# Splitting three groups of matmuls of a graph kernel into two halves of 64 stationary columns

## The chip, the cores and the metric

One Trainium2 chip, of which the kernel uses one core. The time is the device time of one execution in microseconds (us). Of the kernel before, three runs are shown, and one more execution was profiled.

## The reference, cut to what matters

The input is a graph of 3125 nodes with 64 features each and 103125 directed edges. The edges come sorted by their target `dst`, and each has a source `src`, a type out of 16 and a weight. Four graph layers follow one another, each with a residual and a layer norm:

```python
x = layernorm(x + L0(x))   # segment_sum over dst of x[src] @ weight[type]
x = layernorm(x + L1(x))   # concat(mean of x[src] over dst, x) @ W.T + b
x = layernorm(x + L2(x))   # segment_sum of x[src] * edge_weight
x = layernorm(x + L3(x))   # four more such weighted sums; differences of them
                           # (F0, F1, F2), feats @ fc_w.T + bias, PReLU
```

## The kernel before, in words

The nodes lie in 25 chunks (`CH`) of 125 (`PC`), each chunk padded to 128 partitions. The kernel turns the graph into two dense matrices, one of edge weights and one of edge counts, which it builds once and stores in DRAM. Every later layer is then a dense product with one of them.

**The build, 58 to 975 us.** First TensorE multiplies x by the 16 relation matrices and the rows are stored in DRAM as `rel_rows`. Then 806 tiles of 128 edges are worked off, four tiles to a frame. There are two kinds of frames, and TensorE takes them in turn, eight of the first to seven of the second:

- *frames of sums* (`frame_sums`, line L1424): per tile one matmul in fp32 and one in bf16 that scatter weights and counts into a window of the matrices. VectorE makes the one-hot keys (L1017, L1020), ScalarE multiplies them by the weights (L742) and copies results out (L735, L736), and SyncE stores finished blocks of both matrices (L528).
- *frames of rows* (`frame_rows`, L1434): per tile one matmul that adds up the relation rows of the edges by target node, which is layer L0. Its stationary operand is `dsel` (128 edges by 128 nodes, one-hot, made by VectorE at L1033 or L1028), its moving operand `gathered` (128 edges by 65: 64 features and a one). The rows of `gathered` are fetched by GpSimd with one indirect DMA per tile (L647), 28 tiles to a block, in two halves of a buffer. After seven frames of rows the 128 by 65 sum in PSUM bank 6 or 7 goes through `block_out`, `block_turn` (L1408) and `block_add`.

An fp32 matmul of the program stands in the trace as two pairs of a weight load (PEld) and a matmul (PE).

**Between build and products, 975 to 1151 us.** All frames of sums are done, and 27 frames of rows are left (`rest`). TensorE turns the first 20 chunks of the new x (`x1_turned`, L1497), does two frames of rows, multiplies those chunks by the right half of W (`own`, L1502; stationary operand: 64 features by 128 nodes) and then works through the remaining 23 frames of rows, with 36 slices of the count matrix spread evenly between them (`slice_sums`, L1515: five matmuls per slice with 64 stationary columns, chunks with an even number to partitions 0 to 63 and odd ones to 64 to 127). A slice has 937.5 KB, those of the last group 312.5 KB; SyncE loads them (L559, L557) into a ring of five places, and issues a load only when the slice in its place has been used. The last frame of rows ends the sums of layer L0; block, norm and `x_ready` follow, then the last nine slices, with `own` for the last five chunks between them. Only after the last of these loads has been issued does SyncE go on to the weight matrix (L563, L571).

**The products, 1151 to 1519 us.** Five products with the weight matrix (`product`, L1591), each followed by `by_nodes` (L1543), which turns the result back to nodes. `by_nodes` already does for each chunk two matmuls of 64 stationary columns, to partitions 0 to 63 and 64 to 127.

**The dense layer, from 1519 us.** `fc_sums(bank)` (L1620) adds three products for each of up to eight chunks in one PSUM bank: features `ft0`, `y_t` and `ft1`, each 128 by 128 stationary, times `fc_t` (128 by 64). Between bank 0 and bank 1 TensorE turns three more groups of features (L1604), which wait for VectorE (L1274). VectorE then takes banks 0 and 1 (L1293) and does bias, PReLU, residual and norm of the first 16 chunks, then of the other nine.

Of the kernel before, what the change touches and what calls it, by code (L numbers as in the profile page):

```python
# [11 lines left out]
P = 128  # L12
N = 3125
E = 103125
F = 64
RELS = 16
EPS = 1e-5
D1 = F + 1
# [13 lines left out]
G = 4  # L32
# [82 lines left out]
def build(nc, x_in, src_in, dst_in, type_in, weight_in, rel_w, l1_w, l1_b, fc_w, fc_b, prelu_a, out):  # L115
    with ExitStack() as ctx:
        def sb(name, shape, dt=F32):
            return ctx.enter_context(nc.sbuf_tensor(name, shape, dt))
# [50 lines left out]
        wb_t = sb("wb_t", [F, F])  # L169
        fc_t = sb("fc_t", [P, 3, F])  # L170
# [20 lines left out]
        dsel = body.take([P, 2, G, P])  # L191
# [51 lines left out]
        gathered = body.take([P, 2, NT, D1])  # L243
# [22 lines left out]
        x1t = body.take([F, CH * P])  # L266
# [24 lines left out]
        ps = ctx.enter_context(nc.psum_tensor("ps", [P, 8, 512], F32))  # L291
# [121 lines left out]
        FC_BANKS = [2, 3, 0, 1]  # L413
# [890 lines left out]
        def _(pe):  # L1304
# [3 lines left out]
            for q in range(-(-PAIRS // 4)):  # L1308
                if q >= 2:
                    pe.wait_ge(xt_copied, q - 1)  # L1310
                for k in range(4 * q, min(4 * q + 4, PAIRS)):
                    n = min(2, CH - 2 * k)
                    last = pe.transpose(ps[0:n * F, 4 + q % 2, P * (k % 4):P * (k % 4) + P], x0[:, 2 * k:2 * k + n, :].rearrange(FLAT), ident[:, :])
# [114 lines left out]
            def frame_rows(i, half, k, f, b, landed_, tiles, last_one):  # L1428
                pe.wait_ge(dsel_ready, f + 2)
                pe.wait_ge(rows_landed[half][k], landed_)  # L1430
                if k == 0:
                    pe.wait_ge(rel_out, i + 1)
                for s in range(tiles):
                    last = pe.matmul(ps[:, 6 + half, 0:D1], dsel[:, b, s, :], gathered[:, half, G * k + s, :],  # L1434
                                     start=(k == 0 and s == 0), stop=(last_one and s == tiles - 1))
                last.then_inc(rel_done, 1)

            with pe.Fori(0, LOOPS) as it:
                for j in range(2 * SF):
                    half, k = j // SF, j % SF - 1  # L1440
                    frame_sums(2 * SF * it + j, j % 2, G)
                    if k >= 0:
                        i = 2 * it + half
                        if k == 2:
                            block_turn(i - 1)
                        frame_rows(i, half, k, KF * i + k, (KF * half + k) % 2, 16 * G * it + 16 * G, G, k == KF - 1)
            k = 0
            for j in range(NF - SUMS):
                f = SUMS + j
                frame_sums(f, f % 2, min(G, TILES - G * f))  # L1450
                for _ in range(AHEAD[j]):
                    if k == 2:
                        block_turn(MID - 2)
                    frame_rows(MID - 1, 0, k, ROWS + k, k % 2, 16 * G * LOOPS + 16 * G, G, k == KF - 1)
                    k += 1
# [5 lines left out]
            with pe.If(flag > 0):  # L1461
                pe.wait_ge(xcols_ready, 1)
                for k in range(2):
                    last = pe.matmul(ps[0:1, 5, P * k:P * k + P], counts[:, 1 + k:2 + k], ident[:, :], start=True, stop=True)
# [22 lines left out]
            def rows_of(b, k):  # L1487
                tiles = tiles_of(b, k)
                if b > MID and k == 2:
                    block_turn(b - 1)  # L1490
                frame_rows(b, b % 2, k, KF * b + k, (KF * b + k) % 2, 16 * G * (b // 2) + 16 * tiles, tiles, k == frames_of(b) - 1)
# [7 lines left out]

            def own(a, b, place):  # L1500
                for c in range(a, b):
                    last = pe.matmul(place(c), x1t[:, c * P:c * P + P], wb_t[:, :], start=True, stop=True)  # L1502
                last.then_inc(own_put, 1)

            def slice_sums(n):
# [19 lines left out]
            for b, k in rest[2:4]:  # L1525
                rows_of(b, k)
            pe.wait_ge(x1t_copied, FIRST_C // 4)
            own(0, FIRST_C, lambda c: ps[:, (2, 3, 5)[c // 8], F * (c % 8):F * (c % 8) + F])
            pe.wait_ge(y_end_set, 1)
            early = (CG - 1) * GROUPS  # L1530
# [19 lines left out]
            for n in range(early, len(FIRST_ORDER)):  # L1550
                p = n - early
                pe.wait_ge(sum_copied, p + 1)
                if p == 2:
                    pe.wait_ge(x1t_copied, -(-CH // 4))
                    own(FIRST_C, CH, lambda c: ps[:, 7, F * (c - FIRST_C):F * (c - FIRST_C) + F])
                if p == GROUPS - 2:
                    pe.wait_ge(own_read, 1)
                    pe.wait_ge(sum_copied, 2 + FIRST_GROUPS)
                    by_nodes(wa2_t[:, :], 0)
                slice_sums(n)  # L1560
# [54 lines left out]
            def fc_sums(bank):  # L1615
                chunks = range(8 * bank, min(8 * bank + 8, CH))
                for j in range(3):
                    for c in chunks:
                        x = (ft0[:, P * c:P * c + P], y_t[:, c * PC:c * PC + P], ft1[:, P * c:P * c + P])[j]
                        last = pe.matmul(ps[:, FC_BANKS[bank], F * (c % 8):F * (c % 8) + F], x, fc_t[:, (1, 0, 2)[j], :],  # L1620
                                         start=(j == 0 and c % 8 == 0), stop=(j == 2), skip_group_check=True)
                last.then_inc(fc_put, 1)

            pe.wait_ge(cur_ready, 11)
            pe.wait_ge(ft_copied, 11)
            fc_sums(0)
            pe.wait_ge(feats_ready, 6)
            for u in range(11, 14):
                turn(u)
            fc_sums(1)  # L1630
            pe.wait_ge(ft_copied, 14)
            fc_sums(2)
            fc_sums(3)

# [24 lines left out]
```

## Time and profile before

| | us |
|---|---|
| median of three runs | 1557.99 |
| lowest and highest | 1552.28 and 1560.1 |
| the profiled execution | 1554.94 |
| its span, first to last instruction | 1553.1 |

| engine | busy us | share of the span |
|---|---|---|
| PE (matmuls) | 1225.3 | 79% |
| PEld (weight loads) | 893.3 | 58% |
| VectorE (DVE) | 796.6 | 51% |
| ScalarE (ACT) | 780.4 | 50% |
| GpSimd (POOL) | 778.4 | 50% |

The shares are averages over stages with different limits. A line such as L1434 is a line of the kernel before; in the changed kernel the three places are at L1435, L1504 and L1623, since the lines move down by up to three.

### The profile page before, as it was taken

Reading aid. Unit: us, or ns where it says so; the run is one execution under the profiler, and the core shown is the slowest. Engines: PE = TensorE matmul, PEld = TensorE weight load, DVE = VectorE, ACT = ScalarE, POOL = GpSimd, SP = SyncE. Lnnn points to the kernel's source line nnn. Section 1 sums busy time; section 2 is a strip of 40 time slices with the busy share of each in tenths; the row PEclk is TensorE's granted clock in tenths of the full one; section 3 lists DMA queues with packets and bytes.
Section 4 is the critical chain, followed back from the end, with each engine's and each line's share of the span. In section 5 each row is a group of like instructions: output and inputs, shape, how many; then the busy total and the mean of one; then the engine's idle time right before and its main releaser. Section 6 shows DMA issues by size and latency. Waiting matters only on the chain.

```text
span 1553.1 us, 26572 instructions
## 1 busy us (share of the span) xinstructions
PE 1225.3 (79%) x7894; PEld 893.3 (58%) x7895; DVE 796.6 (51%) x2019; ACT 780.4 (50%) x1594; POOL 778.4 (50%) x842
## 2 busy tenths in 40 slices
PE   6577777777676777777777774798859999999995
PEld 3366666666665666666566663555425555545455
DVE  3786857777686867777686785222401100000115
ACT  4487968788786877878787884000000000000011
POOL 3377777777777777777777777774000000000000
PEclk9798989999999999999898997699879999999998
DMA  9339869787797979777786889799998989797960
GB/s 280 152 56 130 116 98 132 117 118 109 110 137 108 136 112 133 106 115 109 110 130 101 123 128 138 252 395 361 365 420 326 366 308 394 280 405 281 403 228 21
DMA packets 235669, 307.19 MB, mean 198 GB/s; under 512 B 189213, under 2 KB 192561, under 8 KB 235553
## 3 DMA queue, kind: packets, MB, share of 16 engines
q1 hardware_dynamic: 206473, 278.38, 69.6%
q0 software_dynamic: 26176, 26.63, 10.0%
q10 hardware_dynamic: 2904, 0.94, 0.4%
q14 instruction: 80, 0.66, 0.2%
q8 instruction: 36, 0.59, 0.1%
HBM read 211.95 MB, written 93.91 MB: 197 GB/s over the span
## 4 chain that ended last, share of the span: by engine, by line
PE 38%; POOL 25%; DMA 12%; issue 12%; DVE 5%; ACT 3%; SPq 3%; ACTq 1%; DVEq 1%; POOLq 0%
POOL body L647 25%; PE ps L1591 21%; DMA body<-rel_rows,body 6%; PE ps L1515 5%; PE ps L1424 4%; DMA body<-weights_t 3%; PE ps L1434 3%; ACT body L742 2%; DVE body L1020 2%; SPq L528 2%; PE ps L1322 1%; DMA counts_t_last<-body 1%; DMA counts_t<-body 1%; PE ps L1543 1%; SPq L563 1%
## 5 line engine op out<-in xcount | busy, mean ns | idle before, releaser
L647 POOL DMA_INDIRECT body<-rel_rows,body x806 | 766.2, 951 | 245.9 <-issue 238.0
L1424 PE MATMUL ps<-body 128*128 128x175 f32 (+5 forms) x2418 | 489.7, 357 | 166.4 <-ACT body L742 154.9
L1424 PEld LDWEIGHTS ps<-body 128*128 128x128 f32 (+1 forms) x2418 | 378.8, 172 | 244.4 <-issue 193.1
L742 ACT ACTIVATE body<-body 128x175 f32<-128x175 bf16 (+3 forms) x808 | 327.5, 477 | 109.8 <-DVE body L1020 84.6
L1591 PE MATMUL ps<-body 128*64 128x375 f32 (+1 forms) x2250 | 355.4, 462 | 27.9 <-DMA body<-weights_t 27.9
L1591 PEld LDWEIGHTS ps<-body 128*64 128x64 f32 x2250 | 187.6, 136 | 187.3 <-issue 116.2
L1434 PE MATMUL ps<-body 128*128 128x65 f32 x1612 | 221.8, 284 | 63.5 <-DMA body<-rel_rows,body 55.5
L1434 PEld LDWEIGHTS ps<-body 128*128 128x128 f32 x1612 | 210.5, 203 | 88.7 <-issue 66.9
L1020 DVE TENSOR_SCALAR body<-body 128x175 bf16<-128x175 f32 (+3 forms) x808 | 245.1, 364 | 0.6 <-issue 0.6
L735 ACT COPY body<-ps 128x950 f32 x203 | 197.4, 973 | 74.3 <-DVE body L998 73.1
L773 ACT COPY y_t<-ps 128x375 f32<-128x375 f32 (+1 forms) x45 | 20.2, 449 | 317.3 <-PE ps L1591 317.3
L997 DVE TENSOR_TENSOR body<-body,ps 128x50 f32 x203 | 50.3, 248 | 220.5 <-PE ps L1424 214.1
L1017 DVE TENSOR_TENSOR body<-ps,body 128x512 f32<-128x512 f32 x202 | 137.2, 679 | 0.3 <-DVE ps L984 0.3
L998 DVE COPY body<-ps 128x475 f32 x203 | 132.1, 651 | 0.0
L1033 DVE TENSOR_TENSOR body<-ps,body 128x512 f32<-128x512 f32 x175 | 119.1, 680 | 6.3 <-PE ps L1434 4.6
L746 ACT CAST body<-body 128x512 bf16<-128x512 f32 x202 | 121.8, 603 | 0.0
L1266 DVE COPY body<-ps 128x1024 f32<-128x1024 f32 (+1 forms) x6 | 5.9, 991 | 212.3 <-PE ps L1543 212.3
L736 ACT COPY body<-ps 128x475 f32 x203 | 113.8, 561 | 0.0
L1515 PE MATMUL ps<-body 128*64 128x375 f32 (+1 forms) x450 | 84.5, 488 | 0.2 <-issue 0.2
L1028 DVE TENSOR_SCALAR body<-body 128x128 f32<-128x128 f32 x106 | 24.0, 308 | 76.3 <-PE ps L1434 75.2
L1515 PEld LDWEIGHTS ps<-body 128*64 128x64 f32 x450 | 35.0, 142 | 35.6 <-issue 31.2
L802 ACT COPY y_t<-ps 128x375 f32<-128x375 f32 (+1 forms) x9 | 4.0, 449 | 93.8 <-PE ps L1515 93.8
(191 smaller groups left out, 434.0 us busy)
## 6 DMA issues: line engine op xcount, KB each, us to landing
body<-weights_t SPq DMA_DIRECT2D x140, 937.5 KB, 7.8
weights_t<-body SPq DMA_DIRECT2D x120, 312.5 KB
counts_t<-body SPq DMA_DIRECT2D x120, 312.5 KB
body<-counts_t SPq DMA_DIRECT2D x40, 937.5 KB, 9.1
body<-rel_rows,body POOLq DMA_INDIRECT x806, 2.5
rel_rows<-body SPq DMA_DIRECT2D x12, 1024.0 KB, 5.9
body<-weights_t_last SPq DMA_DIRECT2D x25, 312.5 KB, 3.0
weights_t_last<-body SPq DMA_DIRECT2D x5, 312.5 KB
```

The lines of the kernel that those rows point to most:

```text
L647: pool.indirect_dma_start(out=gathered[:, b % 2, G * k + s, 0:F], out_offset=None, in_=y_dram[:, :], in_offset=bass.IndirectOffsetOnAxis(a ...
L735: act.copy(stage[:, :, :, bass.ds(q + 1, FW - 1)], frame)
L742: last = act.activation(key_w[:, b, KO[s]:KO[s] + KW[s]], key_b[:, b, KO[s]:KO[s] + KW[s]], ACT.Copy, scale=e_stage[:, half, s0 + s, 2:3])
L746: act.copy(sel_b[:, b, :, :], sel_f[:, b, :, :]).then_inc(sel_ready, 1)
L998: v.tensor_copy(stage[:, 1, :, bass.ds(q2 + 1, FW - 1)], ps[:, 2 * b + 1, 0:FC].rearrange("p (d c) -> p c d", c=CH)[:, :, 1:FW]).then_inc( ...
L1017: v.tensor_tensor(sel_f[:, b, :, :], numbers(G), e_stage[:, half, s0:s0 + G, 0:1].to_broadcast([P, G, P]), ALU.is_equal).then_inc(self_rea ...
L1020: last = v.tensor_scalar(key_b[:, b, KO[s]:KO[s] + KW[s]], iota_f[:, CH * SUB[s][0]:CH * SUB[s][1]], e_stage[:, half, s0 + s, 1:2], None, ...
L1033: v.tensor_tensor(dsel[:, b, :, :], numbers(G), d_stage[:, half, G * k:G * k + G].unsqueeze(2).to_broadcast([P, G, P]), ALU.is_equal).then ...
L1424: last = pe.matmul(ps[:, 2 * b + m, CH * SUB[s][0]:CH * SUB[s][1]], sel[:, b, s, :], key[:, b, KO[s]:KO[s] + KW[s]], start=(s == 0), stop= ...
L1434: last = pe.matmul(ps[:, 6 + half, 0:D1], dsel[:, b, s, :], gathered[:, half, G * k + s, :], start=(k == 0 and s == 0), stop=(last_one and ...
L1515: last = pe.matmul(o, x1[:, c, :], m[:, :, ci, :], start=(c < ends[0] + 2), stop=(c >= ends[1] - 2))
L1591: last = pe.matmul(o, x[:, c, :], m[:, :, ci, :], start=(c < 2), stop=(c >= CH - 2))
```

## The change

At three places of TensorE's program one matmul with 128 stationary columns becomes two with 64, the first to PSUM partitions 0 to 63 and the second to partitions 64 to 127. The moving operand is the same for both and is streamed twice. Operands, banks, order, semaphores and all other engines are as before.

```diff
                 for s in range(tiles):
-                    last = pe.matmul(ps[:, 6 + half, 0:D1], dsel[:, b, s, :], gathered[:, half, G * k + s, :],
-                                     start=(k == 0 and s == 0), stop=(last_one and s == tiles - 1))
+                    for p in (0, P // 2):
+                        last = pe.matmul(ps[p:p + P // 2, 6 + half, 0:D1], dsel[:, b, s, p:p + P // 2], gathered[:, half, G * k + s, :],
+                                         start=(k == 0 and s == 0), stop=(last_one and s == tiles - 1))
                 last.then_inc(rel_done, 1)
...
             def own(a, b, place):
                 for c in range(a, b):
-                    last = pe.matmul(place(c), x1t[:, c * P:c * P + P], wb_t[:, :], start=True, stop=True)
+                    for p in (0, P // 2):
+                        last = pe.matmul(place(c)[p:p + P // 2, :], x1t[:, c * P + p:c * P + p + P // 2], wb_t[:, :], start=True, stop=True)
...
                         x = (ft0[:, P * c:P * c + P], y_t[:, c * PC:c * PC + P], ft1[:, P * c:P * c + P])[j]
-                        last = pe.matmul(ps[:, FC_BANKS[bank], F * (c % 8):F * (c % 8) + F], x, fc_t[:, (1, 0, 2)[j], :],
-                                         start=(j == 0 and c % 8 == 0), stop=(j == 2), skip_group_check=True)
+                        for p in (0, P // 2):
+                            last = pe.matmul(ps[p:p + P // 2, FC_BANKS[bank], F * (c % 8):F * (c % 8) + F], x[:, p:p + P // 2], fc_t[:, (1, 0, 2)[j], :],
+                                             start=(j == 0 and c % 8 == 0), stop=(j == 2), skip_group_check=True)
```

TensorE's order at the end of the build, where `own` and the frames of rows stand between the slices. In each row the shape is stationary columns by moving columns, and xN the number of matmuls of the program. Before:

```order
L1497 MATMUL ps<-ident,body 64x128 x20
L1434 MATMUL ps<-body 128x65 x8
L1502 MATMUL ps<-wb_t,body 128x64 x20
L1515 MATMUL ps<-body 64x375 x5
L1434 MATMUL ps<-body 128x65 x4
L1515 MATMUL ps<-body 64x375 x10
L1434 MATMUL ps<-body 128x65 x4
```

And with the change:

```order
L1498 MATMUL ps<-ident,body 64x128 x20
L1435 MATMUL ps<-body 64x65 x16
L1504 MATMUL ps<-wb_t,body 64x64 x40
L1517 MATMUL ps<-body 64x375 x5
L1435 MATMUL ps<-body 64x65 x8
L1517 MATMUL ps<-body 64x375 x10
L1435 MATMUL ps<-body 64x65 x8
```

Nothing has moved; each group of rows and `own` has twice as many matmuls of half the stationary columns, and all matmuls from the frames of rows on now have 64.

TensorE's order in the dense layer before:

```order
L1543 MATMUL ps<-ident,y_t 64x64 x18
L1620 MATMUL ps<-fc_t,body 128x64 x8
L1620 MATMUL ps<-fc_t,y_t 128x64 x8
L1620 MATMUL ps<-fc_t,body 128x64 x8
L1604 MATMUL ps<-ident,body 128x128 x9
```

And with the change:

```order
L1545 MATMUL ps<-ident,y_t 64x64 x18
L1623 MATMUL ps<-fc_t,body 64x64 x16
L1623 MATMUL ps<-fc_t,y_t 64x64 x16
L1623 MATMUL ps<-fc_t,body 64x64 x16
L1606 MATMUL ps<-ident,body 128x128 x9
```

Here too only the shape and the number differ; the nine turns between the banks stay where they were.

## Rows read from the trace of the kernel before

**Rows 1.** The page's chain that ended last, shares of the span by engine.

```profile
PE 38%; POOL 25%; DMA 12%; issue 12%; DVE 5%; ACT 3%; SPq 3%; ACTq 1%; DVEq 1%; POOLq 0%
```

**Rows 2.** GpSimd's gathers (L647), whole span; ns min/median/max, then idle before them.

```profile
L647 POOL DMA_INDIRECT body<-rel_rows,body x806: 940/944/2167, 57.9 to 1068.4; - x162
  issue: 238.0, 780
```

**Rows 3.** TensorE's waits from 120 to 908 us: total us, times, longest.

```profile
PE ps L1424 <- ACT body L742: 128.4, 109, 4.6
PE ps L1434 <- DMA body<-rel_rows,body: 54.9, 32, 6.1
```

**Rows 4.** Stretches: us, busy us (x instructions) by engine, granted clock, DMA share, GB/s.

```profile
120.00:908.00 788.00, 590.74 (x3497) 508.23 (x3495) 577.54 (x1501) 626.50 (x1301) 596.30 (x630) 0.92 0.80 118
990.00:1000.00 10.00, 10.00 (x36) 4.75 (x37) 4.03 (x8) 0.00 (x0) 7.87 (x8) 0.53 0.59 209
1000.00:1060.00 60.00, 60.00 (x374) 32.90 (x370) 15.82 (x68) 2.83 (x6) 45.37 (x49) 1.00 1.00 381
1095.00:1150.00 55.00, 33.18 (x248) 17.08 (x244) 17.21 (x27) 2.64 (x5) 0.00 (x0) 0.81 1.00 409
```

**Rows 5.** TensorE's timeline around `own` and the frames of rows: start, us, instructions.

```profile
981.16 2.45 PE L1434 MATMUL ps<-body 128*128 128x65 f32 x16
983.54 6.83 PE L1502 MATMUL ps<-wb_t,body 64*128 64x64 f32 x40
990.30 4.01 PE L1515 MATMUL ps<-body 128*64 128x375 f32 x10
...
1035.48 1.11 PE L1434 MATMUL ps<-body 128*128 128x65 f32 x8
1036.52 2.11 PE L1515 MATMUL ps<-body 128*64 128x375 f32 x10
...
1072.89 2.11 PE L1515 MATMUL ps<-body 128*64 128x375 f32 x10
...
1079.44 0.66 PE L1434 MATMUL ps<-body 128*128 128x65 f32 x4
...
1093.10 1.32 PE L1502 MATMUL ps<-wb_t,body 64*128 64x64 f32 x10
```

**Rows 6.** Timeline, SyncE's and GpSimd's last issues of large early slices and gathers.

```profile
1059.23 3.39 SPq L559 DMA_DIRECT2D body<-counts_t  x2
1068.40 1.01 POOL L647 DMA_INDIRECT body<-rel_rows,body  x1 [0.31 <-issue]
```

**Rows 7.** From issue to landing: slices issued 1060 to 1080 us, gathers 975 to 1070.

```profile
body<-counts_t SPq DMA_DIRECT2D x6, 937.5 KB, 9.2
...
DMA to landing us min/median/max: 5.6/5.9/6.4
```

**Rows 8.** Timeline of the end of the last product and the dense layer.

```profile
1497.89 2.02 PE L1543 MATMUL ps<-ident,y_t 128*64 128x64 f32 x62
1499.69 8.38 PE L1591 MATMUL ps<-body 128*64 128x375 f32 x50
...
1519.12 2.00 PE L1620 MATMUL ps<-fc_t,body 128*128 128x64 f32 x16
...
1521.37 1.42 DVE L1274 SCALAR_TENSOR_TENSOR body<-body 128x576 f32<-128x576 f32 x2
...
1524.53 1.15 PE L1604 MATMUL ps<-ident,body 128*128 128x128 f32 x9
...
1525.51 1.90 PE L1620 MATMUL ps<-fc_t,body 128*128 128x64 f32 x16
...
1531.02 0.69 DVE L1293 TENSOR_TENSOR body<-ps,small 128x512 f32<-128x512 f32 x1 [5.60 <-PE ps L1620]
```

**Rows 9.** Timeline, TensorE at the low clock: frames of sums and node turns.

```profile
840.00 7.01 PE L1424 MATMUL ps<-body 128*128 128x175 f32 x24 [2.84 <-ACT body L742]
...
1111.98 2.19 PE L1543 MATMUL ps<-wa_t,y_t 128*64 128x64 f32 x36 [3.52 <-DVE y_t L1217]
```

## The prediction, made before the changed kernel ran

> **What bounds the kernel now.** TensorE is busy for most of the span, but the chain that ended last runs through it for 38% only, and through GpSimd for 25% [rows 1]. So the first thing to read is which engine sets the pace in which stage.
>
> From 58 to 1068 us it is GpSimd. Its 806 gathers start from 57.9 to 1068.4 us, 1.255 us apart, of which 0.94 us is the instruction and some 0.3 us the gap that the trace calls issue; nothing holds it up for long [rows 2]. Seven frames of rows need 28 gathers, 35.1 us, and in that time eight frames of sums pass, 4.39 us each. TensorE keeps up: from 120 to 908 us it is busy for 591 of 788 us, and it waits 128 us for ScalarE's weighted keys and 55 us for gathers to land [rows 3, 4]. A faster frame of rows makes these waits longer there, and nothing else.
>
> From 981 to 1080 us TensorE has fallen behind the gathers and is the engine without a gap: 10.0 busy us of 10 and 60.0 of 60 [rows 4]. But the DMA engines are at their limit beside it, at a share of 1.00 and 381 GB/s from 1000 to 1060 us, after 0.59 from 990 to 1000. After that the last count slices and the weight slices keep them at 1.00 until 1150 us [rows 4], so whatever comes earlier at 1080 us comes earlier at 1150 too. In the five products nothing changes. The dense layer is TensorE alone again, until VectorE takes bank 1 at 1531.02 us [rows 8].
>
> **What a pair of halves costs.** The kernel holds both forms. `by_nodes`, halves that alternate between lower and upper partitions as in the change, starts 62 matmul instructions in 1.80 us (1497.89 to 1499.69), 29 ns each, so 116 ns for a chunk of four. `fc_sums`, one operand of 128 columns, takes 5.41 us for 48 instructions (1519.12 to 1524.53), 113 ns each, so 225 ns for a tile of two [rows 8]. Two halves are then in flight at once, and the form with twice the instructions takes half the time. A frame of rows, 65 moving columns, takes 1.04 us for its eight (1035.48 to 1036.52), 130 ns each [rows 5]; as halves, 16 by 29 ns is 0.46 us. One column more, and whatever makes 130 out of 113, lets me take 33 ns, 0.53 us: 0.51 us less per frame. At the low clock (1.2 of 2.4 GHz) the halves cost 61 ns each, 36 in 2.19 us [rows 9].
>
> One rule speaks against this. The Trainium skill, "TensorE: Matmul & The Clock Gate", section on LDWEIGHTS, says that a weight load takes its number of columns over 1.2 GHz. Then two loads of 128 and four loads of 64 are the same 213 ns per tile, and if loads queued the change would gain nothing at all. The row of `by_nodes`, four in 116 ns, does not agree with loads that queue across halves.
>
> **The sum, part by part.**
>
> *Frames of rows up to 975 us (179 of 202):* zero, hidden behind GpSimd. If that cover were gone it would be 179 by 0.51, 91 us, which is not to be had.
>
> *Own product of the first 20 chunks.* It takes 6.76 us now (983.54 to 990.30) [rows 5]. As 80 halves it takes 2.3 us at 29 ns or 4.9 us at 61 ns: 1.9 to 4.4 us less. I take 3.
>
> *The 23 frames of rows after it.* 22.5 by 0.51 is 11.5 us; with `own` and 0.5 us from the two frames ahead of it, TensorE would have its work up to 1080.1 us done by 1065. Two things are late next. First the gathers: the last is issued at 1068.40 [rows 6] and lands 5.9 us later at the median, 6.4 at most [rows 7], so about 1074.4, and the last frame, of two tiles, ends at about 1074.7 in place of 1080.1 (1079.44 plus 0.66) [rows 5]. GpSimd's pace does not change, so the gain here is at most 5.4 us, or 6.5 if a last gather lands sooner. Second the slices: the last large early one is issued at about 1062.3, lands 9.2 us later, 1071.5, and is used at 1072.89 [rows 5 to 7]. DMA time is to be recovered only where it was idle, 4.1 us in 990 to 1000 [rows 4]; 3 us sooner it lands at 1068.5. From there to the end it is 7.2 us now, less 3.5 frames by 0.51: 5.4, so 1073.9. Both say 1074 to 1075. I take 5.4 us for the whole stretch, with 2.5 (no DMA time recovered, and a low clock after waits) and 6.5 as ends.
>
> *Own product of the last five chunks,* between the last slices, ahead of which SyncE's weight loads queue: 1.32 us now [rows 5], 20 halves by 29 ns is 0.58. 0.7 us less; ends 0 and 0.8.
>
> *Dense layer.* Bank 0: 96 halves by 29 ns is 2.8 us in place of 5.4, done at 1521.9. The turns that follow wait for VectorE's features, which end at 1522.8 (1521.37 plus 1.42) [rows 8]: 0.9 us of the gain is lost to this wait. The turns take 1.0 us (1524.53 to 1525.51), to 1523.85, and bank 1 another 2.8 and a tenth for the end, to 1526.8. VectorE takes it then and not at 1531.02: 4.2 us less. Behind it VectorE is busy without a break with what banks 0 and 1 give, so banks 2 and 3 stay hidden. With 33 ns in place of 29 it is 3.5, and it cannot be more than 4.7.
>
> Sum: 5.4 + 0.7 + 4.2 = 10.3 us. Against the profiled execution, 1554.94 us, that is 1544.6. The median of the three runs is 3.05 us higher, so 1547.7 us against 1557.99.
>
> **A cost that I put at zero.** In the loop TensorE now goes from 128 stationary columns to 64 and back in every frame. The Trainium skill, "TensorEngine Tiling (Array Packing)", Key Properties, says that a change of tiling mode drains the engine. The trace has such changes: between slices (64) and rows (128) after 990 us, a frame of rows takes 1.04 us with them [rows 5]. If each change did cost a few hundred ns in the loop it would fall into the 183 us of waits [rows 3]; after 990 us the change takes such switches away.
>
> **The rivals.**
>
> 1. *Only the tail gains.* The slices are bound by the DMA engines, and TensorE, which now waits for gathers, may be granted the low clock, which it had for about half of 990 to 1000 us (0.53) [rows 4]. For it: the share of 1.00, and slack of 1.4 us only between landing and use of the last large slice. Against: at 1080 us TensorE is 5 us behind the last gather. Then 4.2 + 0.7 = 4.9 us, 1553 us.
> 2. *Weight loads queue,* the skill's rule above. By the rows it would be: a tile costs what it does now, 225 to 260 ns, and the time stays 1558 us. `by_nodes` speaks against it; only the accumulation over tiles, which `by_nodes` lacks, leaves it a chance.
> 3. *Slower: each half pays the full price* of 113 ns, since consecutive halves of an accumulation in one bank exclude each other. A tile then costs 0.45 us in place of 0.23: a frame 0.9 us more, and 22.5 frames 20 us, `own` 4, banks 0 and 1 another 10.8. TensorE has the place in 981 to 1080 us where this decides, from any price above 65 ns per half. About 35 us, 1593 us. The halves of `by_nodes` speak against it, and so do slices (L1515), which accumulate in halves.
> 4. *Slower: the clock in the loop.* It is 0.92 on average from 120 to 908 us. At the low level a frame of sums takes 3.5 us (24 instructions in 7.01) [rows 9], and with its rows about 4.5, over the 4.39 us that GpSimd leaves. If TensorE, with 0.5 us less to do per frame, were granted the low level most of the time, with waits for the other engines some 0.2 us a frame would be lost, 40 us: 1598 us. It decides where the loop's mean falls under about 0.75. Against: the work is the same, and TensorE still works over half the time.
> 5. *More than forecast:* the last gathers land in 3 us with fewer slices in the way and the low clock around 990 ends sooner. 15 us less, 1543 us.
>
> **How the numbers follow.** Forecast (4 to 13 us faster than 1558, own range 1545 to 1551) 0.60; rival 5, 0.04; rival 1, 0.22; rival 2, 0.05; rival 3, 0.05; rival 4, 0.04. Half a per cent, 7.8 us, is about what a measurement of this kernel can tell from no change. Faster by more is the forecast and rival 5, 0.64; within it rivals 1 and 2, 0.27; slower rivals 3 and 4, 0.09. The range goes from a little below rival 5 to the weak end of rival 1 (3.5 of dense layer and no more, with a us of spread): 1541 to 1556.
>
> **What would show it.** Rows of frames at 0.5 us and a bank of the dense layer at 2.8 us between turns; new waits of TensorE for gathers between 1010 and 1075 us; the last frame of rows at 1074 to 1075 us; VectorE's L1293 for bank 1 some 4 us nearer to the last turns of nodes; GpSimd's last gather still at 1068, and a loop clock still near 0.92. It is wrong if the last frame of rows ends at 1077 us or later, if a half costs over 40 ns at the full clock, or if the last gather moves.

## The result, and the profile after

The changed kernel takes 1543.45 us, median of seven runs (1541.42 to 1544.52), the kernel before 1552.33 us in the seven runs beside them (1551.03 to 1560.1). The ratio is 0.9922, 95% interval 0.9907 to 0.9938. Measured twice more, on two other chips, it was 0.9938 (0.9917 to 0.9958) and 0.9935 (0.9915 to 0.9955), with medians 9.0 and 11.0 us apart. The change saves 9 to 11 us. The profiled execution took 1544.52 us, its span is 1542.8 us in place of 1553.1.

The page of the changed kernel, its chain by engine, to be held against [rows 1]:

```profile
PE 31%; POOL 31%; DMA 16%; issue 12%; DVE 4%; SPq 4%; ACT 2%; ACTq 1%; DVEq 0%; POOLq 0%
```

The chain now stays on GpSimd longer: TensorE has given up the stretch before 1080 us to it. The waits of TensorE from 120 to 908 us in the changed kernel (total us, times, longest), against [rows 3]:

```profile
PE ps L1424 <- ACT body L742: 146.9, 114, 5.0
PE ps L1435 <- DMA body<-rel_rows,body: 80.9, 48, 4.9
```

They grew from 183 to 228 us. TensorE's busy time there fell from 591 to 551 us, and nothing came of it in the loop. The stretches of the changed kernel, against [rows 4]:

```profile
120.00:908.00 788.00, 550.81 (x4745) 443.87 (x4746) 575.87 (x1499) 626.70 (x1299) 596.24 (x630) 0.92 0.81 118
990.00:1000.00 10.00, 9.55 (x84) 5.34 (x81) 3.49 (x16) 0.47 (x1) 7.64 (x8) 1.00 1.03 398
1000.00:1060.00 60.00, 55.83 (x484) 29.16 (x482) 14.99 (x68) 2.84 (x6) 45.58 (x48) 1.00 1.02 396
```

The granted clock of the loop is 0.92 as before. From 990 to 1000 us it is 1.00 in place of 0.53, and the DMA engines, which were idle for 4.1 us there, are full. Read microsecond by microsecond, the kernel before is granted the full clock from 982 to 986 us, then the lower level again until 999; the changed kernel is granted the full clock from 984 us on and keeps it until 1060.

TensorE's timeline in the changed kernel where `own`, the last frames of rows and the last slices stand, against [rows 5]:

```profile
982.41 2.00 PE L1435 MATMUL ps<-body 128*64 128x65 f32 x32
984.34 2.66 PE L1504 MATMUL ps<-wb_t,body 64*64 64x64 f32 x80
...
1069.95 0.69 PE L1435 MATMUL ps<-body 128*64 128x65 f32 x16
1070.44 1.27 PE L1517 MATMUL ps<-body 128*64 128x125 f32 x20
1077.06 0.70 PE L1435 MATMUL ps<-body 128*64 128x65 f32 x8 [5.35 <-DMA body<-rel_rows,body]
1078.53 1.10 PE L1408 MATMUL ps<-body 125*125 125x65 f32 x4 [0.77 <-DVE body L1007]
1083.61 1.27 PE L1498 MATMUL ps<-ident,body 128*64 128x128 f32 x5 [3.97 <-DVE body L1166]
1085.04 4.96 PE L1517 MATMUL ps<-body 128*64 128x375 f32 x20 [0.16 <-issue]
1089.92 0.80 PE L1504 MATMUL ps<-wb_t,body 64*64 64x64 f32 x20
```

A frame of rows at the full clock starts its 16 instructions in 0.49 us (1069.95 to 1070.44), 31 ns each, where eight took 1.04. `own` of 20 chunks takes 2.6 us (984.34 to the first slice at 986.93, at a granted clock of 0.94) in place of 6.76 at 0.66. But the last frame waits 5.35 us for its rows and ends at 1077.76 (1077.06 plus 0.70), 2.3 us sooner than before and not 5.4. SyncE's and GpSimd's issues in the same execution show why, against [rows 6]:

```profile
1068.39 3.69 SPq L559 DMA_DIRECT2D body<-counts_t  x5
...
1069.37 0.94 POOL L647 DMA_INDIRECT body<-rel_rows,body  x1 [0.30 <-issue]
```

Five large count slices are issued from 1068.39 us on, the first of them ahead of the last gather at 1069.37, whose rows then take 7.7 us to TensorE. The dense layer of the changed kernel, against [rows 8]:

```profile
1511.50 1.27 PE L1545 MATMUL ps<-ident,y_t 128*64 128x64 f32 x36 [0.35 <-ACT y_t L773]
1512.60 1.10 PE L1623 MATMUL ps<-fc_t,body 128*64 128x64 f32 x32
1513.53 1.10 PE L1623 MATMUL ps<-fc_t,y_t 128*64 128x64 f32 x32
...
1514.95 1.42 DVE L1274 SCALAR_TENSOR_TENSOR body<-body 128x576 f32<-128x576 f32 x2
...
1516.42 1.21 PE L1606 MATMUL ps<-ident,body 128*128 128x128 f32 x9 [0.86 <-DVE body L1274]
...
1517.56 1.15 PE L1623 MATMUL ps<-fc_t,body 128*64 128x64 f32 x32
...
1520.63 0.69 DVE L1293 TENSOR_TENSOR body<-ps,small 128x512 f32<-128x512 f32 x1 [3.66 <-PE ps L1623]
```

A pass of a bank starts 32 instructions in 0.93 us, 29 ns each, the turns wait 0.86 us for VectorE's features, and VectorE has bank 1 at 9.13 us after the last turn of nodes began (1511.50 to 1520.63). Before it was 13.10 (1517.92 to 1531.02).

### The profile page after: what moved, and what is told of

Its sections match the earlier page's. It is cut to its first block, busy times and chain, and to the rows that moved or that the text cites. A ratio compares the mean times of both kernels' runs of the same rounds, so it can differ in the third digit from the quotient of the medians.

```text
span 1542.8 us, 30196 instructions
## 1 busy us (share of the span) xinstructions
PE 1159.4 (75%) x9706; PEld 804.2 (52%) x9707; DVE 794.0 (51%) x2019; ACT 781.4 (51%) x1594; POOL 778.7 (50%) x842
## 4 chain that ended last, share of the span: by engine, by line
PE 31%; POOL 31%; DMA 16%; issue 12%; DVE 4%; SPq 4%; ACT 2%; ACTq 1%; DVEq 0%; POOLq 0%
POOL body L647 31%; PE ps L1593 21%; DMA body<-rel_rows,body 6%; DMA body<-weights_t 3%; PE ps L1424 3%; DMA body<-counts_t 3%; PE ps L1517 3%; SPq L528 2%; DMA counts_t<-body 2%; PE ps L1322 1%; PE ps L1435 1%; ACT body L742 1%; PE ps L1545 1%; SPq L563 1%; DMA counts_t_last<-body 1%
## 5 line engine op out<-in xcount | busy, mean ns | idle before, releaser
L647 POOL DMA_INDIRECT body<-rel_rows,body x806 | 766.4, 951 | 246.0 <-issue 240.5
L1593 PE MATMUL ps<-body 128*64 128x375 f32 (+1 forms) x2250 | 356.5, 462 | 24.1 <-DMA body<-weights_t 22.3
L1593 PEld LDWEIGHTS ps<-body 128*64 128x64 f32 x2250 | 190.5, 136 | 181.7 <-issue 109.3
L1435 PE MATMUL ps<-body 128*64 128x65 f32 x3224 | 150.5, 234 | 93.2 <-DMA body<-rel_rows,body 88.3
L1435 PEld LDWEIGHTS ps<-body 128*64 128x64 f32 x3224 | 124.9, 144 | 138.8 <-issue 112.0
L1517 PEld LDWEIGHTS ps<-body 128*64 128x64 f32 x450 | 35.8, 136 | 42.1 <-issue 24.7
## 6 DMA issues: line engine op xcount, KB each, us to landing
body<-weights_t SPq DMA_DIRECT2D x140, 937.5 KB, 9.4
body<-counts_t SPq DMA_DIRECT2D x40, 937.5 KB, 10.7
```

The costliest lines, as they stand in the source:

```text
L647: pool.indirect_dma_start(out=gathered[:, b % 2, G * k + s, 0:F], out_offset=None, in_=y_dram[:, :], in_offset=bass.IndirectOffsetOnAxis(a ...
L1435: last = pe.matmul(ps[p:p + P // 2, 6 + half, 0:D1], dsel[:, b, s, p:p + P // 2], gathered[:, half, G * k + s, :], start=(k == 0 and s == ...
L1517: last = pe.matmul(o, x1[:, c, :], m[:, :, ci, :], start=(c < ends[0] + 2), stop=(c >= ends[1] - 2))
L1593: last = pe.matmul(o, x[:, c, :], m[:, :, ci, :], start=(c < 2), stop=(c >= CH - 2))
```

## The experiments

Each kernel was timed in five rounds beside the kernel before. The first four share a chip (before: 1556.33 us), the next four another (1554.33), the last three a third (1556.16).

**Only the dense layer split.** The change's third hunk alone.

> Only the dense layer is split; frames of rows and own product are as before. Theory (the tail gains by itself): from the last turn of nodes to VectorE's take of bank 1 it was 33.1 us before and 29.2 with the whole change; this kernel should have 29.2 too and be 3.9 us faster, ratio 0.9975. Rival (the tail gained because an earlier stage shifted the clock): the 33.1 us stay and the ratio is 1.000.

1550.76 us, ratio 0.9969 (0.9954 to 0.9984). From the last big turn of nodes to VectorE's take of bank 1 it is 29.17 us (1497.84 to 1527.01), the same as with the whole change (1491.46 to 1520.63). The gain of the tail is its own, 4.0 us by the profile; the two spans differ by 4.0 as well (1553.1 and 1549.1). The rival falls: the granted clock of the dense layer is 1.00 before, here and, up to bank 1, with the whole change. The medians give 5.6 us, with single executions of this kernel from 1547.42 to 1558.27.

**Only the frames of rows split.** The first hunk alone.

> Only the frames of rows are split. Theory (TensorE catches up with the gathers before the last of them, whatever own costs): the last frame of rows ends 2 to 3 us sooner than before, after a wait for the gathers, and the time falls by 2 to 4 us, ratio 0.9975 to 0.9985. Rival (own's 4 us were needed, since the slices are bound by DMA and the first of them come later): the last frame of rows ends less than 1 us sooner, ratio within 0.9995 and 1.

1549.91 us, ratio 0.996 (0.9946 to 0.9974), 6.4 us: more than I expected. TensorE and the issues in this kernel:

```profile
1069.34 0.95 POOL L647 DMA_INDIRECT body<-rel_rows,body  x1 [0.31 <-issue]
...
1070.17 3.46 SPq L559 DMA_DIRECT2D body<-counts_t  x5
...
1071.48 0.69 PE L1435 MATMUL ps<-body 128*64 128x65 f32 x16
1073.04 0.43 PE L1435 MATMUL ps<-body 128*64 128x65 f32 x8
```

Here the five slices are issued after the last gather, and the last frame starts 3.7 us behind that gather, without a wait, and ends at 1073.5, 6.6 us sooner than before and 4.3 sooner than with the whole change. So the whole change ends that stretch later than its first part alone. Little of this lead is left at the end, though: the last big turn of nodes starts at 1492.06, against 1491.46 with the whole change.

**Only the own product split.** The second hunk alone.

> Only the own product is split. Theory: own of 20 chunks takes 2.7 us in place of 6.8, so TensorE, still without a gap up to 1080 us, ends its last frame of rows up to 3 us sooner, limited by the gathers' landing; with 0.5 us from the last five chunks 2 to 4 us faster, ratio 0.9975 to 0.999. Rival (DMA is the bound for the slices): TensorE waits for slices instead and the last frame of rows stays at 1080 us, ratio 0.9997.

1548.45 us, ratio 0.9952 (0.9935 to 0.9969), again more than expected. TensorE's timeline around it:

```profile
985.25 4.53 PE L1503 MATMUL ps<-wb_t,body 64*64 64x64 f32 x80
```

At the low clock (granted 0.50) the 80 halves take 4.5 us, with the whole change 2.6. TensorE has no wait for a slice from 990 to 1080 us; the last frame of rows ends at 1077.0, 3.1 us sooner, and SyncE's first weight slice is issued at 1094.72 in place of 1098.76, 4.0 us sooner. The two spans differ by 5.5 us (1553.1 and 1547.6): these 4.0, and 1.5 in the products. The other 2.3 of the 7.9 us between the medians lie between executions of one kernel: the profiled one of the kernel before took 1554.94 us against a median of 1556.33, this one 1549.38 against 1548.45. The rival falls: slices do not hold TensorE up here.

Only 2.3 us of this are `own` itself (6.76 to 4.45). From the end of `own` to the end of the last frame of rows it is 87.3 us in place of 89.8, with the same instructions. What differs there in TensorE's rows is the granted clock. The stretches from 990 to 1000 us of this kernel and of the one described below that leaves `own` whole, against [rows 4]:

```profile
990.00:1000.00 10.00, 10.00 (x56) 4.86 (x53) 4.96 (x12) 0.00 (x0) 7.87 (x8) 0.90 0.92 317
990.00:1000.00 10.00, 10.00 (x59) 6.37 (x60) 4.04 (x8) 0.00 (x0) 7.56 (x9) 0.67 0.89 323
```

In the four profiled kernels with `own` whole the granted clock is at its lower level (0.50) until 993 to 999 us: before until 999, only dense 996, `own` whole 996, only rows 993. In three of them it is full for a stretch ahead of that (before from 982 to 986) and falls again while TensorE runs `own` without a gap. With only `own` split it is low until 992. In the eight profiles with `own` and the frames ahead of it split it is full from 979 to 985 us on and stays so to 1060. So part of what the rows and `own` gain here is the clock. How many us that is stays open, as no run separates the clock from the shape, and the two kernels with nothing changed at this place already differ by 3 us (999 and 996).

The three parts alone give 5.6, 6.4 and 7.9 us by the medians, 19.9 together, and the change 9 to 11. By the spans of the profiled executions they give 4.0, 5.8 and 5.5, 15.3 together, and the change 10.3. So rows and `own` do not add up, and what they share is the stretch that ends with the last gathers.

**The halves of the dense layer one group after the other.**

```diff
-                    for c in chunks:
+                    for p, c in [(p, c) for p in (0, P // 2) for c in chunks]:
```

> The whole change, but in the dense layer all eight lower halves of a pass come first and then all eight upper ones, so that consecutive matmuls go to the same partitions. Same operands and as many instructions. Theory (halves are cheap because two at different partitions are in flight together): an instruction costs 53 ns or more in place of 29, a bank 5.1 us or more in place of 2.8, and the kernel is 4 us slower than the change, about the gain of the dense layer. Rival (64 columns are cheap by themselves): 29 ns and no difference to the change.

TensorE and VectorE in this kernel:

```profile
1512.49 1.27 PE L1545 MATMUL ps<-ident,y_t 128*64 128x64 f32 x36 [0.35 <-ACT y_t L773]
1513.59 1.68 PE L1622 MATMUL ps<-fc_t,body 128*64 128x64 f32 x29
...
1518.39 1.20 PE L1606 MATMUL ps<-ident,body 128*128 128x128 f32 x9
...
1524.47 0.69 DVE L1293 TENSOR_TENSOR body<-ps,small 128x512 f32<-128x512 f32 x1 [5.29 <-PE ps L1622]
```

The bank's 96 instructions take 4.80 us (1513.59 to 1518.39), 50 ns each. From the last turn of nodes to VectorE's bank 1 it is 11.98 us (1512.49 to 1524.47), 2.85 more than with alternating halves; the time is 1548.8 us, ratio 0.9957 (0.9941 to 0.9973), so the kernel gains 7.5 us where the change gains 9 to 11. The rival falls and the theory stands, with a smaller size: at the same granted clock, 1.00, alternation between lower and upper partitions is what brings 50 ns down to 29. And 50 ns is still under half of the 113 ns of an operand of 128 columns, so 1.1 of the 4.0 us comes without it.

**The change itself again.**

> The change itself once more, beside the kernel before on the same chip, for the size of the difference. The two profiled executions differ by 10.3 us of span, the medians of seven runs by 8.9 us. Theory: 9 to 12 us, ratio 0.992 to 0.994. If about 2.5 us of the profiled difference was chance in the waits between the products, it varies from one execution to the next.

1545.38 us, ratio 0.9938 (0.9917 to 0.9958). From the first weight slice's issue to the last big turn of nodes its profile has 397.9 us (1095.18 to 1493.10), the first profile of the change 396.4, the kernel before 399.1. In that stretch no instruction differs. Other profiled kernels have 397.6 (only own), 398.5 (only dense), 401.2 (only rows), so some 2 to 4 us of it vary. TensorE's waits for weight slices in it vary too, 27.9 us before, 22.3 and 24.8 in these two profiles of the change, 26.7 with only the rows split; that the landing of the slices is the cause is argued and not tested.

**The loop's frames of rows left whole.** `frame_rows` takes a number of parts, 1 in the loop and the ten frames after it, 2 for the last 27:

```diff
-                    for p in (0, P // 2):
+                    for p in range(0, P, P // parts):
```

> The change, but the 175 frames of rows inside the build loop and beside its last ten frames of sums keep 128 stationary columns; only the 27 later frames are split. Theory (the loop is paced by GpSimd): the same time as the change within 0.1%, last gather at the same place; the loop has some 90 us less waiting of TensorE. Rival (the loop's splitting matters by the clock or by the switch of shape): more than 2 us either way.

1543.82 us, ratio 0.9927 (0.9907 to 0.9946), 1.6 us from the change on the same chip (1545.38), which is within the spread. Its TensorE is busy for 593 us from 120 to 908, in place of 551 in the first profile of the change and 558 in the one beside it. Its waits for ScalarE and for gathers are 180 us there and not 217, so 37 us less, where I had expected 90. Granted clock 0.92 again. Within this spread 700 of the 806 tiles gain nothing from the change, as the prediction had it, and neither do they lose by the switch of shape.

**The last count slices behind the last gathers.**

```diff
             for n, (g, cg) in enumerate(FIRST_ORDER):
+                if n == (CG - 1) * GROUPS:
+                    sp.wait_ge(rows_landed[(NB - 1) % 2][LAST_F - 1], 16 * G * ((NB - 1) // 2) + 16 * tiles_of(NB - 1, LAST_F - 1))
                 sp.wait_ge(slice_used, n + 1)
```

> The change, but SyncE issues the last nine count slices only when the rows of the last frame have landed. Theory (the last gathers landed late, 7.7 us after issue in place of 5.9, because five slices were issued at 1068.4 us ahead of them): the last gather lands within 4 us, the last frame of rows ends at about 1074 in place of 1077.8 us; the slices come later, but in time for the most part, so 1 to 3 us faster than the change. Rival (the landing does not depend on them): last frame still at 1077 or later, and the late slices cost some us.

1540.57 us, ratio 0.9908 (0.989 to 0.9927), 4.8 us faster than the change beside it. The issues and the last two frames:

```profile
1070.01 0.69 PE L1437 MATMUL ps<-body 128*64 128x65 f32 x16 [0.77 <-DMA body<-rel_rows,body]
1070.04 0.94 POOL L649 DMA_INDIRECT body<-rel_rows,body  x1 [0.30 <-issue]
1072.64 0.32 SPq L561 DMA_DIRECT2D body<-counts_t  x1
1072.76 0.45 PE L1437 MATMUL ps<-body 128*64 128x65 f32 x8 [1.00 <-DMA body<-rel_rows,body]
```

The last gather is there 2.7 us after its issue, in place of 7.7, and the last frame ends at 1073.2 although this execution's gathers were 0.7 us later. The late slices cost nothing that shows: SyncE's first weight slice is issued at 1090.63, against 1095.05 with the change, and the last big turn of nodes starts at 1487.60, against 1491.46. The rival falls. The theory named all five slices as ahead of the gather; in the change's profile they are issued over 3.7 us, and the gather comes 1.0 us after the first.

**Bank 1 ahead of the turns.**

```diff
             fc_sums(0)
+            fc_sums(1)
             pe.wait_ge(feats_ready, 6)
             for u in range(11, 14):
                 turn(u)
-            fc_sums(1)
```

> The change, but bank 1 of the dense layer comes directly behind bank 0, ahead of the nine turns that wait for VectorE's features (banks 0 and 1 do not need them). Theory (the wait of 0.9 us and the turns of 1.1 us stand on the path to VectorE's bank 1): VectorE has bank 1 some 2 us sooner, 1.9 us faster than the change, banks 2 and 3 stay hidden. Rival (VectorE is busy with the features then): 0 to 1 us, since VectorE ends the features at the same time as bank 1 ends.

VectorE takes bank 1 6.91 us after the last turn of nodes began (1512.58 to 1519.49), 2.2 us less than with the change. The time is 1543.11 us, 2.3 us less than the change beside it, ratio 0.9921 (0.9902 to 0.9941).

**Own product whole, rows and dense layer split.**

> The change without its second part: own product with 128 stationary columns, frames of rows and dense layer split. Theory (what own gains, the burst of count slices takes back: with own split TensorE uses slice 32 before the last gathers are issued, so five large slices go ahead of them; with own whole it uses it later): the last frame of rows ends at 1073 to 1075 us, sooner than the 1077.8 of the change, and the time is 0 to 3 us less than that of the change. Rival (own's gain adds up): 2 to 4 us slower than the change.

1546.3 us, ratio 0.9941 (0.9921 to 0.9961), 1.2 us slower than the change beside it. The issues and the last frame in this kernel:

```profile
1070.94 0.95 POOL L647 DMA_INDIRECT body<-rel_rows,body  x1 [0.30 <-issue]
...
1073.14 3.39 SPq L559 DMA_DIRECT2D body<-counts_t  x5
...
1075.85 0.28 PE L1435 MATMUL ps<-body 128*64 128x65 f32 x2
```

Neither the theory nor the rival holds as I put it. The slices are indeed issued late, at 1073.14 against a last gather at 1070.94, but then TensorE has not caught up: its last frame starts at 1075.85 without a wait, and the end is 1076.4. Measured from the last gather's issue that is 5.5 us, against 8.4, 8.1 and 7.1 in the three profiles of the change. So splitting `own` is worth 1.2 us in the whole by the medians, though 7.9 by itself. By the profiles it brings nothing ahead of the products: SyncE's first weight slice is issued at 1093.80 here, and at 1095.05, 1095.18 and 1094.07 in the three profiles of the change.

**Both edits together.**

> The change with both edits that helped: the last nine count slices issued only when the last gathered rows have landed, and bank 1 of the dense layer ahead of the nine turns. Theory (independent stages, the gains add): 2 us faster than slices_after_gathers, about 1538.5 us, ratio to the kernel before 0.989 to 0.991. Rival (the turns' edit only moves a wait): no better than 1540.5 us.

1538.28 us, ratio 0.989 (0.987 to 0.991): 2.3 us faster than with the slices' edit alone (on another chip), and 6.9 us faster than the change beside it. The two edits alone gave 4.8 and 2.3 us, so the gains add. VectorE has bank 1 at 6.92 us after the last turn of nodes began, and the last gather reaches TensorE 2.7 us after its issue (1068.81 to 1071.53). This is the fastest kernel of the study.

**The change a third time.**

> The change itself again, on the same chip as the two others of this group, to compare them with it directly. Theory: 1543 to 1546 us, last frame of rows at 1077 us or later, unless the gathers run a microsecond sooner as a whole. If the burst of slices falls behind the last gather by chance in this execution, it ends near 1074.

1545.14 us, ratio 0.9935. Five large slices are issued from 1065.67 to 1074.8, the last gather among them at 1068.57, and the last frame starts at 1075.0, 6.4 us later. It is between the two cases that I named: with the slices ahead of the gather, the landing varies from 6.4 to 7.7 us.

How long the last gather took from issue to TensorE's last frame:

| kernel | first large slice after the small ones | last gather | last frame of rows starts | us |
|---|---|---|---|---|
| change | 1068.39 | 1069.37 | 1077.06 | 7.7 |
| change again | 1068.34 | 1069.88 | 1077.30 | 7.4 |
| loop's rows whole | 1069.51 | 1070.48 | 1077.86 | 7.4 |
| change a third time | 1065.67 | 1068.57 | 1075.00 | 6.4 |
| bank 1 ahead of turns | 1064.94 | 1067.45 | 1074.38 | 6.9 |
| dense in blocks | 1069.13 | 1069.53 | 1076.38 | 6.9 |
| own whole | 1073.14 | 1070.94 | 1075.85 | 4.9 |
| rows only | 1070.17 | 1069.34 | 1073.04 | 3.7 |
| slices after gathers | 1072.64 | 1070.04 | 1072.76 | 2.7 |
| both edits | 1071.41 | 1068.81 | 1071.53 | 2.7 |

With rows only and with `own` whole the last frame does not wait for its rows, so that their landing took no longer than this. The three kernels left out (before, only dense, only own) had not caught up with the gathers: their last frame starts 11.0, 9.0 and 5.8 us after the last gather, without a wait.

## Why the prediction was right or wrong, point by point

The direction was right, and so was the size of the gain, but the size in part by luck. 10.3 us were forecast, the medians are 8.9, 9.0 and 11.0 us apart, and the two spans differ by 10.3. The parts do not agree with the forecast in the same way. Up to SyncE's first weight slice 6.1 us were forecast (5.4 and 0.7) and 3.7 came (1098.76 to 1095.05). The products were put at nothing and 2.7 us less was seen. The dense layer gave 4.0 of 4.2. What was missing in the first part was made up where no gain had been forecast. The time that was named, 1547.7 us, was not met: 1543.45 is 4.3 us below it, and below the forecast's own range of 1545 to 1551, though within the wide one.

**Two steps failed.** The first is in the mechanism, the landing of the last gathers: "the last is issued at 1068.40 [rows 6] and lands 5.9 us later at the median, 6.4 at most [rows 7], so about 1074.4". It was issued at 1069.37 and its rows were used 7.7 us later. Of what the prediction named as signs of being wrong, two came: the last frame of rows ends at 1077.76, later than 1077, and the last gather moved, by 1.0 us. A half costs 29 to 31 ns and not over 40. New waits for gathers between 1010 and 1075 us had been named too: from 1010 to 1080 us TensorE waits nine times for count slices, 3.4 us together, and only once for a gather, the last, 5.35 us.

The second is the last one of the sum: "The median of the three runs is 3.05 us higher, so 1547.7 us against 1557.99." Single executions of the kernel before go from 1548.4 to 1560.1 us, and of the three shown, two were in the upper part. Over seven runs its median is 1552.33. Against that, 1547.7 reads as a gain of 4.6 us, half of what was measured. The sum had been made against 1554.94 and gave 1544.6, within 1.2 us of the result. That is luck too, as 1554.94 is one execution; it happens to lie near the kernel's medians in the three later groups (1554.33 to 1556.33), and against 1552.33 the same sum gives 1542.0. The changed kernel's seven runs spread over 3.1 us only, the two later groups of six over 5.7 and 1.2.

**The stretch up to the last gathers** was the right place and the wrong number: 5.4 us taken, 2.3 in the first profile. Of its parts, `own` gained 4.2 us (3 taken; the granted clock was 0.94 in place of 0.66), a frame of rows cost 0.49 (0.53 taken). Then GpSimd ended 1.0 us later, of which it had started 0.6 us later (58.45 in place of 57.87); this varies from one execution to the next (last gather 1067.5 to 1071.1 us over the profiled kernels). The last frame itself took 0.70 in place of 0.3. And the landing that I took from [rows 7], 5.9 us, was 7.7: that row was of gathers in a steady flow of slices, and a TensorE that is ahead also brings SyncE's next five large slices ahead of the last gathers. I had computed that the slices would be used sooner and did not ask what their places in the ring would then trigger. Holding these slices back brings a landing of 2.7 us instead, and 4.8 us of time.

**Between 1080 and 1098 us** 0.7 us was taken for `own` and 1.4 came. `own` gave 0.5 and the two slices ahead of it 1.3 us (4.96 in place of 6.25, granted clock 0.80 from 1085 to 1090 us in place of 0.63 from 1086.9 to 1093.1); the block turn and norm ahead of them took 0.4 more at the low clock (L1408 1.10 in place of 0.65).

**The products** were to change nothing, and 2.7 us less was seen (399.1 to 396.4). Over all thirteen profiled kernels this stretch has 396.2 to 401.2 us with the same instructions; the runs leave it open whether all of it is chance. What was said of 1150 us held: the first product's second run of matmuls, 1151.43 us before, starts 3.4 us sooner with the whole change, 6.4 with only the rows split and 7.2 with the slices held back. What varies lies behind it: of the 6.4 us, 5.8 are left at the last big turn of nodes, while the change's 3.4 have become 6.4.

**The dense layer**: 4.2 forecast, 3.97 measured. The wait of the turns for the features was forecast at 0.9 us and is 0.86.

**Zeros.** The loop: right, shown by the kernel that leaves its frames whole, with the clock at 0.92. The switch of tile shape in the loop: no cost that shows.

**Rivals.** Only the tail: the slices did become a limit in part (TensorE waits 11 times for count slices, 3.9 us together, from 980 to 1100 us) but not the bound. More than forecast: its 1543 us is the time measured, but by another way; its low clock around 990 us did end sooner, its gathers in 3 us came only where the slices were held back, and its 15 us did not come. Queued weight loads and the full price per half fell with 29 and 31 ns. By the Trainium skill's rule on weight loads ("TensorE: Matmul & The Clock Gate", LDWEIGHTS) four loads of 64 columns take 213 ns of load time, an estimate. Halves that do not alternate come near it with 200 ns for a tile of four; in turn to lower and upper partitions the four take 116 to 124 ns in all. So the trace speaks against loads that queue across the halves, and not against the time of one load, and the measurement decides. The clock in the loop did not fall.

## What to carry to other kernels

For fp32 matmuls with few moving columns (64 or 65 here), two halves of 64 stationary columns to lower and upper partitions, issued in turn, cost about half of one operand of 128 (58 to 62 ns in place of 113 to 130). But a faster engine also lets queues behind it issue sooner: where a slow gather ends a stage, try holding large loads back until it has landed. Compare a forecast with the measurement part by part, since a sum can agree while its parts do not. And with a baseline that spreads over 0.7%, forecast the difference; neither one execution nor three are enough for a time to half a per cent.

## What the runs showed of the hardware that I had not expected

- Halves that do not alternate cost 50 ns per instruction, under half of the 113 ns of 128 columns. So part of the gain does not need the alternation.
- A small indirect gather (32 KB) takes 2.7 us from issue to use with no other load issued around it, and up to 7.7 us where five loads of 937.5 KB began to be issued 1 us ahead of it.
- The own product of 20 chunks in halves took 2.5 to 2.8 us in the eight profiles with halves in the frames ahead of it too (granted 0.94 in the first), and 4.5 us at 0.50 where only `own` was split.
- With `own` whole the granted clock rose to full in three of four profiles, at 982 to 986 us, and fell again while TensorE had no gap; in the eight profiles with both in halves it rose at 979 to 985 us and stayed.
